# A Mamba block, two FFN kinds and attention on eight cores: first transfers alone, state 0's input product on VectorE, key squares in two buffers

## The chip, the cores and the metric

The kernel runs on the 8 cores of one Trainium2 chip, each with its own share of the batch and no exchange between them. The time is the device time of the slowest core, in microseconds. The engines of a core are TensorE (PE in the rows, PEld its weight loads), VectorE (DVE), ScalarE (ACT), GpSimd (POOL) and SyncE (SP); transfers are issued from SyncE (SPq) and, a few at the start, from ScalarE (ACTq).

## The reference, cut to what matters

Four blocks, each added to x (4 x 512 x 512) through a gate tanh(g). The first is a selective-state-space block over the context, gated by SiLU of the normalised x:

```python
x = x + tanh(g_xattn[0]) * mamba(ctx_1024, layernorm(x))      # below
x = x + tanh(g_ffn[0])   * top1_of_2_experts(layernorm(x))    # 2 x 2048 hidden, leaky square
x = x + tanh(g_xattn[1]) * attention(layernorm(x), ctx_1024)  # 16 heads, rms-normed q and k
x = x + tanh(g_ffn[1])   * top4_of_16_experts(layernorm(x))   # 16 x 352 hidden, SiLU-gated

# mamba(hidden, z):
u = silu(conv4(in_proj_w @ hidden) + conv_b)
dt_lo, B, C = split(x_proj_w @ u)                 # 16, 16 and 16 rows
delta = softplus(dt_proj_w @ dt_lo + dt_proj_b)   # 512 channels
for t in range(512):                              # for each of 16 states n
    state = state * exp(delta[t] * A) + (delta[t] * u[t]) * B[t]
    y[t]  = sum_n state * C[t]
y = (y + D * u) * silu(z)
```

## The kernel before, in words

Each core takes 256 of the 512 tokens of one batch row (the recurrence needs all 512). Matrices in fp32 are multiplied in three passes of rounded parts: `hi` is the rounding to fp32r (made by ScalarE, now and then by VectorE), `lo` the rest (made by GpSimd for the front weights and by VectorE for the back weights), and TensorE adds hi x hi, hi x lo and lo x hi (`passes`, issued at L273). The program is written engine by engine with semaphores; the order on each engine is the order in the text, and there is no scheduler.

**Start.** SyncE issues the context (`ctx_feat`, two halves of 256 KB into `CTX_RAW`), weights 0 (`front(0)`, 512 KB), the whole x of the row (`x_nat`, 1 MB), weights 1 and 2, and later ones as buffers come free. ScalarE's queue issues small columns, `in_proj` (two halves of 256 KB) and two small matrices. TensorE warms up with products of the identity (`keep_clock`, L530), then computes `in_proj` (L538) half by half. ScalarE pads its result (L879), VectorE adds the convolution's earlier taps (L1152), ScalarE applies SiLU and rounds weights 0 and 1 in between (`front_high`, L831). Then come `x_proj` (L550), seven more products of the identity, `dt_proj` (L555) and softplus: ScalarE's Abs, Exp and Ln and VectorE's `rounding_rest`, `relu_and_log` and `step_size` (L1183, L1177, L1188). VectorE normalises z (L1192) ahead of these. GpSimd makes the rest of weights 3 (L1468) and the products delta x u (L1512), four tiles of 128 channels.

**States.** 16 states, 4 tiles each. For each state VectorE multiplies delta x u with the B row for two tiles (L1216), GpSimd for the other two (L1507), ScalarE makes the decays (L953, one exponential a tile, in two PSUM banks `DA_BANK`), VectorE runs the four recurrences (L1228), GpSimd multiplies with the C row (L1530), TensorE sums into y (L587). B and C rows are fetched by SyncE (`input_row`, `output_row`). In the same time TensorE projects values and keys for the attention (`kv_unit`, units 0 to 31; 16 to 31 are the keys of heads 0 to 15) into banks 5 and 6, and ScalarE copies them out (`copy_kv`, L843 and L849). For a key it squares first (L848) into the one buffer `KSQ`, and TensorE sums the squares with a selecting matrix (`key_squares`, L512). `PER_STEP` gives the units of each state, `HIGH_AT` the state in which ScalarE rounds a next weight, `LOW_AFTER` when GpSimd makes its rest.

**Behind the states.** y is gated by SiLU(z) (L1241), transposed (L604) and added to x (L1245); layer norm, transposes (L524), then the FFN's 32 hidden tiles (`hidden`, `project`). While they run VectorE normalises the 16 keys (`normalise_key`, L1255), one at each tile in `KEY_AT`; their scales are fetched in pairs (`key_norms`, 512 KB, on SyncE's queue). Then the queries and the attention, head by head (`scores`, `transpose_p`, `attend`, `out_project`; the keys' parts by `key_high`, L1329, and `key_low`, L1545), and last the 44 tiles of the 16 experts.

Which unit goes before which wait is what the change touches; the lines are:

## Time and profile before

| | |
|---|---|
| median of 3 runs | 583.47 us (583.11 to 592.92) |
| the profiled execution | 581.48 us |
| its span, slowest core (6) | 579.6 us; all cores 573.4 to 579.6 |
| TensorE busy | 539.6 us, 93% of the span |
| VectorE busy | 416.5 us, 72% |
| GpSimd busy | 365.8 us, 63% |
| ScalarE busy | 345.8 us, 60% |
| transfers | 81.72 MB, 141 GB/s in the mean |

In time: the start until about 43 us, the states until about 141, the FFN from 153 to 253, the attention to 380, the experts to the end. A busy TensorE is not TensorE at its peak, as matmuls are pipelined and their ends are modelled.

### The profile page before, as it was taken

The page shows a single profiled execution, that of the slowest core. Times are in us where ns is not written, and L with a number is a line of the kernel's source. Part 1 is how long each engine was busy: PE and PEld are TensorE (multiplying, and loading weights), DVE is VectorE, ACT ScalarE, POOL GpSimd, SP SyncE. Part 2 cuts the span into 40 slices and gives each one's busy share as a digit, 9 for nine tenths or more (in the row PEclk, how much of TensorE's full clock was granted, in tenths as well). Part 3 has the DMA queues.
Part 4 walks back from the last instruction along what each step waited for, and adds up shares of the span by engine and source line. Part 5 has one row for each costly group of instructions (what it writes and reads, how often), then busy time and mean ns, then how long its engine had stood idle before and what let it go on. Part 6 is the DMA issues. An engine that isn't in the chain of part 4 may idle for free.

```text
span 579.6 us, 8794 instructions; the slowest of 8 cores (573.4 to 579.6 us)
## 1 busy us (share of the span) xinstructions
PE 539.6 (93%) x3012; PEld 429.3 (74%) x3012; DVE 416.5 (72%) x664; ACT 345.8 (60%) x660; POOL 365.8 (63%) x256
## 2 busy tenths in 40 slices
PE   6888989988888999978999998989999999999997
PEld 3355634333587999866788887778999999999996
DVE  1777998978479878976888788855565555655564
ACT  2887666677456656545758686644545545455451
POOL 0669999898045464544586868507676776767761
PEclk8989999989999999999899999999999999999999
DMA  8273334431264777552224312124544654554540
GB/s 235 72 165 89 102 92 99 91 118 48 80 191 182 249 252 249 189 182 74 74 79 140 130 54 109 38 74 146 189 186 171 209 191 151 212 183 170 194 146 36
DMA packets 26444, 81.72 MB, mean 141 GB/s; under 512 B 3121, under 2 KB 5313, under 8 KB 26274
## 3 DMA queue, kind: packets, MB, share of 16 engines
q1 hardware_dynamic: 25808, 80.47, 42.7%
q10 hardware_dynamic: 594, 0.71, 0.5%
q8 instruction: 24, 0.39, 0.3%
q14 instruction: 18, 0.15, 0.1%
HBM read 80.01 MB, written 1.16 MB: 140 GB/s over the span
## 4 chain that ended last, share of the span: by engine, by line
PE 44%; DVE 6%; issue 3%; ACT 2%; POOL 1%; DVEq 0%; ACTq 0%
PE bank L273 42%; PE bank L710 1%; DVE p_lo L1402 1%; DVE arena L1369 1%; DVE nb L1358 1%; DVE k_parts L1329 0%; ACT f_hi L831 0%; DVE bn L1119 0%; PE bank L688 0%; POOL f_lo L1476 0%; ACT p_hi L1067 0%; DVE rr L1365 0%; ACT xn_hi L859 0%; ACT bank L1035 0%; DVE arena L1344 0%
## 5 line engine op out<-in xcount | busy, mean ns | idle before, releaser
L1476 POOL TENSOR_TENSOR f_lo<-f_raw,f_hi 128x512 fp32r<-128x512 f32 x124 | 183.7, 1501 | 124.6 <-ACT f_hi L831 124.6
L273 PE MATMUL bank<-xn_hi,f_hi 128*128 128x256 f32 x472 | 133.3, 283 | 1.8 <-POOL f_lo L1476 1.1
L273 PE MATMUL bank<-xn_hi,f_lo 128*128 128x256 f32 x472 | 133.3, 283 | 0.0
L273 PE MATMUL bank<-xn_lo,f_hi 128*128 128x256 f32 x472 | 132.5, 283 | 0.0
L273 PE MATMUL bank<-b_hi,k_parts 128*128 128x512 f32 x304 | 107.3, 394 | 6.2 <-DVE k_parts L1276 5.6
L1115 DVE TENSOR_TENSOR b_lo<-arena,b_hi 128x512 fp32r<-128x512 f32 x76 | 81.7, 1075 | 41.4 <-ACT b_hi L837 41.3
L273 PEld LDWEIGHTS bank<-xn_hi,f_hi 128*128 128x128 f32 x472 | 90.3, 191 | 7.0 <-issue 1.7
L273 PEld LDWEIGHTS bank<-xn_lo,f_hi 128*128 128x128 f32 x472 | 89.9, 191 | 2.7
L273 PEld LDWEIGHTS bank<-xn_hi,f_lo 128*128 128x128 f32 x472 | 90.3, 191 | 0.0
L1228 DVE TENSOR_TENSOR_SCAN arena<-bank,arena 128x512 f32<-128x512 f32 x64 | 73.2, 1204 | 8.4 <-ACT bank L953 7.9
L831 ACT ACTIVATE f_hi<-f_raw 128x1024 fp32r<-128x1024 f32 x70 | 73.4, 1053 | 0.1
L837 ACT ACTIVATE b_hi<-arena 128x512 fp32r<-128x512 f32 x92 | 58.0, 630 | 24.4 <-PE bank L273 14.1
L273 PEld LDWEIGHTS bank<-b_hi,k_parts 128*128 128x128 f32 x304 | 57.4, 189 | 18.1 <-DVE b_lo L1115 7.5
L1097 ACT ACTIVATE arena<-bank 128x256 f32<-128x256 f32 x44 | 16.9, 384 | 83.4 <-PE bank L273 83.4
L273 PE MATMUL bank<-b_lo,k_parts 128*128 128x512 f32 x152 | 60.0, 395 | 0.0
L1442 DVE TENSOR_TENSOR bank<-bank,arena 128x256 f32<-128x256 f32 x44 | 19.0, 433 | 53.1 <-PE bank L273 49.0
L953 ACT ACTIVATE bank<-arena,neg_a 128x512 f32<-128x512 f32 x64 | 43.2, 691 | 19.1 <-DVE arena L1228 19.1
L1530 POOL TENSOR_TENSOR arena<-arena 128x512 f32<-128x512 f32 x31 | 39.1, 1277 | 7.9 <-DVE arena L1228 3.3
L1507 POOL TENSOR_TENSOR arena<-arena 128x1024 f32<-128x1024 f32 x16 | 38.0, 2377 | 0.9
L587 PE MATMUL bank<-arena,ident 128*128 128x512 f32 x64 | 31.5, 612 | 0.7 <-DVE arena L1235 0.6
L1549 POOL TENSOR_TENSOR v_parts<-values,v_parts 128x512 fp32r<-128x512 f32 x16 | 20.6, 1290 | 18.0 <-ACT v_parts L1010 17.9
L273 PEld LDWEIGHTS bank<-b_lo,k_parts 128*128 128x128 f32 x152 | 28.8, 190 | 3.2
(213 smaller groups left out, 1039.7 us busy)
## 6 DMA issues: line engine op xcount, KB each, us to landing
arena<-w_back SPq DMA_DIRECT2D x46, 512.0 KB, 4.8
f_raw<-w_gu SPq DMA_DIRECT2D x44, 512.0 KB, 4.1
f_raw<-w_fc SPq DMA_DIRECT2D x16, 512.0 KB, 6.1
f_raw<-w_kv SPq DMA_DIRECT2D x8, 512.0 KB, 7.5
arena<-bc_dram SPq DMA_DIRECT2D x16, 256.0 KB, 4.7
arena<-rk_dram SPq DMA_DIRECT2D x8, 512.0 KB, 6.1
f_raw<-w_q SPq DMA_DIRECT2D x8, 512.0 KB, 4.8
arena<-bc_dram SPq DMA_DIRECT2D x16, 128.0 KB, 5.1
```

Of the source, the lines that this page charges most:

```text
L273: ins = pe.matmul(out, w, m, start=first and n == 0, stop=last and n == len(terms) - 1)
L587: pe.matmul(bank[Y_BANK + pair][:], ident[:], prod[n % 2][:, pair * PAIR:(pair + 1) * PAIR, :], start=False, stop=n == NS - 1)\
L831: act.activation(front_parts(i)[0][:], f_raw[:, i % RAWS, :], ACT.Copy).then_inc(s_fh, 1)
L837: act.activation(b_hi[:, i % 2, :], b_raw[i % 4], ACT.Copy).then_inc(s_bh, 1)
L953: act.activation(decays(r), unit(DELTA + m), ACT.Exp, scale=neg_a[:, m * NS + n:m * NS + n + 1]).then_inc(s_da, 1)
L1115: dve.tensor_tensor(b_lo[:, i % 2, :], b_raw[i % 4], b_hi[:, i % 2, :].bitcast(F32), ALU.subtract).then_inc(s_blo, 1)
L1228: dve.tensor_tensor_scan(state, decays(r), state, 0.0, ALU.mult, ALU.add).then_inc(s_scan, 1)
L1442: dve.tensor_tensor(gated(), bank[4 + t % 3][:, HALF:T], half(SILU_G, t % 2), ALU.mult).then_inc(s_gt, 1)
L1476: ins = pool.tensor_tensor(lo[:, n], f_raw[:, i % RAWS, n], hi[:, n].bitcast(F32), ALU.subtract)
L1507: pool.tensor_tensor(units(STATE + KD * (j + 1) - k, k), units(DU + KD - k, k), rows, ALU.mult).then_inc(s_inp, 1)
L1530: pool.tensor_tensor(prod[n % 2][:, m:m + PAIR, :], units(STATE + KD * (n % 2) + m, PAIR)[:, :, HALF:T], rows, ALU.mult)\
L1549: pool.tensor_tensor(v_parts[:, 1, :, :], values[:, :, h * HD:(h + 1) * HD], v_parts[:, 0, :, :].bitcast(F32), ALU.subtract)\
```

## The change

- SyncE waits for the context and `in_proj` before it issues weights 0 and what follows; it no longer fetches B row 0 in full.
- State 0's input product is made by VectorE alone, in two parts with two recurrences after each (`pool_tiles(0)` is 0). The normalisation of z goes from VectorE to GpSimd.
- The squares of keys go to two buffers (`SQUARES`); TensorE sums the squares of key h - 2 ahead of the projection of key h.
- ScalarE's weight roundings in the states go between the first and second decay of the next state, those of state 0's copies one behind each decay; the last rounding stands ahead of SiLU.
- The second warm-up has 4 instead of 7 products. z's scale is computed between the two Abs.
- y is transposed in two pairs into banks 3 and 4, xn into banks 0 and 1.
- The key products move to other FFN tiles (`KEY_AT`), and in the attention `key_high(1)` goes ahead of `row_bias(0, 1)`.

```diff
+SQUARES = (KSQ, 12)
+        def yt_bank(t):
+            return bank[DA_BANK + t]
         def pool_tiles(n):
-            return 2
+            return 2 if n else 0
-        KEY_AT = [5 + 13 * h // 8 for h in range(HEADS)]
+        KEY_AT = [6 + 7 * h // 5 for h in range(HEADS)]
@@ sync
             for k in range(KC):
                 sp.dma_start(unit(CTX_RAW + k), ctx_feat[:, k, :]).then_inc(s_ci[k], 16)
+            for k in range(KC):
+                sp.wait_ge(s_ci[k], 32)
             front(0)
...
+            input_row(1)
             for n in range(2):
-                input_row(n)
                 output_row(n)
@@ tensor
             def kv_units(us):
                 for u in us:
+                    if u - GROUPS * KV >= 2:
+                        key_squares(u - GROUPS * KV - 2)
                     kv_unit(u)
-                    if u - GROUPS * KV >= 1:
-                        key_squares(u - GROUPS * KV - 1)
...
-            keep_clock(7, bank[4])
+            keep_clock(4, bank[4])
...
+            for pair in range(PAIRS):
+                pe.wait_ge(s_yg, (pair + 1) * PAIR)
+                for t in range(TOK):
+                    for m in range(pair * PAIR, (pair + 1) * PAIR):
+                        ins = pe.transpose(yt_bank(t)[:, m * P:(m + 1) * P], yg[:, m, t * P:(t + 1) * P], ident[:])
+                    if pair == PAIRS - 1:
+                        ins.then_inc(s_yt, 1)
+            first_key = GROUPS * KV
+            key_squares(late_units[0] - first_key - 2)
+            kv_unit(late_units[0])
             for t in range(TOK):
-                for m in range(KD):
-                    pe.wait_ge(s_yg, KD)
-                    ins = pe.transpose(bank[t][:, m * P:(m + 1) * P], yg[:, m, t * P:(t + 1) * P], ident[:])
-                ins.then_inc(s_yt, 1)
-            first_key = GROUPS * KV
-            kv_unit(late_units[0])
-            key_squares(late_units[0] - first_key - 1)
-            for t in range(TOK):
-                transpose_xn(0, t, bank[2 + t])
+                transpose_xn(0, t, bank[t])
+            key_squares(late_units[1] - first_key - 2)
             kv_unit(late_units[1])
-            key_squares(late_units[1] - first_key - 1)
...
             hidden(0)
+            key_squares(late_units[2] - first_key - 2)
             kv_unit(late_units[2])
@@ scalar
-                    if h >= 1:
-                        act.wait_ge(s_ssq, h)
-                    act.activation(unit(KSQ), ..., ACT.Square).then_inc(s_ksq, 1)
+                    if h >= 2:
+                        act.wait_ge(s_ssq, h - 1)
+                    act.activation(unit(SQUARES[h % 2]), ..., ACT.Square).then_inc(s_ksq, 1)
...
                     act.activation(decays(r), unit(DELTA + m), ACT.Exp, ...).then_inc(s_da, 1)
-                    if n == 0 and m == 1:
-                        copy_kv(2)
-                    if m == 1:
-                        held = step_units[n - 1][1:] if n >= 1 else range(3, BEFORE_SCAN)
-                        for u in held:
+                    if n == 0:
+                        for u in ((), (2,), (3,), (4, 5))[m]:
                             copy_kv(u)
-                        if not held:
-                            extras(n)
-                if n == NS - 1:
-                    act.preload_act_table(ACT.Silu)
-                    ...
-                for u in step_units[n][:1]:
-                    copy_kv(u)
-                if held:
-                    extras(n)
+                    elif m == 0:
+                        if n - 1 in HIGH_AT:
+                            front_high(HIGH_AT[n - 1])
+                    elif m == 1:
+                        for u in step_units[n - 1][n > 1:]:
+                            copy_kv(u)
+                    elif m == KD - 1:
+                        if n == NS - 1:
+                            front_high(HIGH_AT[n])
+                            act.preload_act_table(ACT.Silu)
+                            ...
+                        copy_kv(step_units[n][0])
@@ vector
-            dve.wait_ge(s_rz, 1)
-            for m in range(KD):
-                dve.tensor_scalar(z[:, m, :], unit(X_NAT + m)[:, HALF:T], ..., ALU.subtract, ALU.mult).then_inc(s_zn, 1)
...
+            dve.wait_ge(s_du, PAIR)
+            scan_inputs(0).then_inc(s_in0, 1)
+            dve.wait_ge(s_in0, 1)
+            for m in range(PAIR):
+                scan(0, m)
+            dve.wait_ge(s_du, KD)
+            scan_inputs(0, PAIR).then_inc(s_in, 1)
+            dve.wait_ge(s_in, 1)
+            for m in range(PAIR, KD):
+                scan(0, m)
...
             query_sums(1, 0)
+            key_high(1)
             row_bias(0, 1)
             normalise(0, (0,))
-            key_high(1)
@@ gpsimd
+            pool.wait_ge(s_rz, 1)
+            for m in range(KD):
+                pool.tensor_scalar(z[:, m, :], unit(X_NAT + m)[:, HALF:T], ..., ALU.subtract, ALU.mult).then_inc(s_zn, 1)
             front_low(ROUNDED_BY_DVE)
             for m in range(KD):
                 delta_u(m)
             pool.wait_ge(s_du, KD)
-            pool.wait_ge(s_zn, KD)
-            scan_inputs(0)
```

## Rows read from the trace of the kernel before

**Rows 1.** The page's head: span of the slowest core, range over the cores
```profile
span 579.6 us, 8794 instructions; the slowest of 8 cores (573.4 to 579.6 us)
```

**Rows 2.** Timeline, core 6: start, us, engine, line, what; idle before and its releaser
```profile
0.74 0.85 SPq L410 DMA_DIRECT2D arena<-ctx_feat  x2
...
8.60 8.83 PE L538 MATMUL bank<-arena 128*128 128x512 f32 x16 [4.04 <-DMA arena<-in_proj]
...
13.38 1.06 ACT L874 ACTIVATE p_hi<-arena 128x1024 fp32r<-128x1024 f32 x1 [6.82 <-DMA arena<-in_proj]
...
14.95 0.60 ACT L879 ACTIVATE arena<-bank 128x512 f32<-128x512 f32 x1 [0.52 <-PE bank L538]
```

**Rows 3.** Timeline, core 5: TensorE and ScalarE at the start
```profile
6.64 7.25 PE L538 MATMUL bank<-arena 128*128 128x512 f32 x16 [2.08 <-DMA arena<-in_proj]
...
11.40 0.60 ACT L879 ACTIVATE arena<-bank 128x512 f32<-128x512 f32 x1
```

**Rows 4.** Windows, core 6: stretch, us, PE busy (count), granted clock, DMA share, GB/s
```profile
8.00:12.00 4.00, 3.40 (x4) 0.59 0.99 303
...
2.00:16.00 14.00, 9.96 (x26) 0.88 0.89 267
```

**Rows 5.** Timeline, core 6: ScalarE rounds weights 1
```profile
21.96 1.05 ACT L831 ACTIVATE f_hi<-f_raw 128x1024 fp32r<-128x1024 f32 x1
```

**Rows 6.** Timeline, core 6: from the second warm-up to delta x u
```profile
26.35 1.83 PE L530 MATMUL bank<-ident 128*128 128x128 f32 x14
...
27.42 0.63 ACT L912 ACTIVATE k_parts<-arena 49x512 fp32r<-49x512 f32 x1 [0.48 <-DVE arena L1168]
...
31.70 1.38 DVE L1192 TENSOR_SCALAR arena<-arena,mv,rz 128x256 f32<-128x256 f32 x4 [2.71 <-ACT rz L927]
...
33.76 2.38 POOL L1468 TENSOR_TENSOR q_lo<-f_raw,q_hi 128x1024 fp32r<-128x1024 f32 x1 [3.18 <-DVE q_hi L1195]
...
36.93 1.27 POOL L1512 TENSOR_TENSOR arena<-arena 128x512 f32<-128x512 f32 x1 [0.79 <-PE bank L559]
```

**Rows 7.** Core 6, states: VectorE's input product, its waits for decays (47 to 165 us), two
```profile
L1216 DVE TENSOR_TENSOR arena<-arena,bank x16: 1195/1195/1215, 41.5 to 135.2; 128x1024 f32<-128x1024 f32 x16
...
DVE arena L1228 <- ACT bank L953: 7.9, 4, 3.1
...
48.22 2.34 DVE L1228 TENSOR_TENSOR_SCAN arena<-bank,arena 128x512 f32<-128x512 f32 x2 [3.09 <-ACT bank L953]
...
118.28 4.57 DVE L1228 TENSOR_TENSOR_SCAN arena<-bank,arena 128x512 f32<-128x512 f32 x4 [2.38 <-ACT bank L953]
```

**Rows 8.** Timeline, core 6: a square sum, the copy behind it, a weight rounding
```profile
95.91 1.03 PE L512 MATMUL bank<-arena,sel 128*16 128x512 f32 x2
...
97.03 0.60 ACT L848 ACTIVATE arena<-bank 128x512 f32<-128x512 f32 x1 [2.28 <-PE bank L512]
...
116.54 1.06 ACT L831 ACTIVATE f_hi<-f_raw 128x1024 fp32r<-128x1024 f32 x1
```

**Rows 9.** Timeline, core 1: state 0's third recurrence
```profile
48.70 2.34 DVE L1228 TENSOR_TENSOR_SCAN arena<-bank,arena 128x512 f32<-128x512 f32 x2 [4.61 <-ACT bank L953]
```

**Rows 10.** Timeline, core 6: SiLU of z
```profile
140.79 1.06 ACT L965 ACTIVATE arena<-arena 128x1024 f32<-128x1024 f32 x1
```

**Rows 11.** Waits, core 6, 165 to 250 us: total us, times, longest
```profile
ACT b_hi L837 <- DMA arena<-w_back: 5.1, 2, 4.0
...
PE bank L273 <- DVE k_parts L1276: 3.8, 4, 1.5
```

**Rows 12.** One line, core 6: key products, ns min/median/max, first and last start
```profile
L1255 DVE SCALAR_TENSOR_TENSOR keys<-keys,gqk,arena x16: 730/926/1799, 175.0 to 244.0; 128x512 f32<-128x512 f32 x16
```

**Rows 13.** Timeline, core 6: key 1 ahead of its scores
```profile
271.52 0.69 DVE L1358 TENSOR_REDUCE nb<-bank 128x1 f32<-128x512 f32 x1 [0.26 <-PE bank L273]
...
272.99 0.42 DVE L1329 CAST k_parts<-keys 128x512 fp32r<-128x512 f32 x1
...
274.80 1.12 PE L273 MATMUL bank<-k_parts,q_hi 128*128 128x512 f32 x2 [1.96 <-POOL k_parts L1545]
```

More of the change, by code:

```diff
@@ L352, in pool_tiles @@
         def pool_tiles(n):
-            return 2
-        KEY_AT = [5 + 13 * h // 8 for h in range(HEADS)]
-        def pool_inputs(n):
-            return sum(pool_tiles(s) > 0 for s in range(n + 1))
+            return 2 if n else 0
+        KEY_AT = [6 + 7 * h // 5 for h in range(HEADS)]
         step_units = []
@@ L1501, in scan_inputs @@
                 j = n % 2
-                pool.wait_ge(s_bb[j], 16 * sum(pool_tiles(i) > 0 for i in range(j, n + 1, 2)))
+                pool.wait_ge(s_bb[j], 16 * ((n - 1) // 2 + 1))
                 if n >= 2:
```

63 lines of the change are left out of this document (30 added, 33 removed).

## The prediction

> **What bounds it.** I read the page first: the slowest core, 6, spans 579.6 us, and the eight cores lie between 573.4 and 579.6 [rows 1]. Its execution took 581.48 us, 1.9 more than the span; the median of the three runs is 583.47, 2.0 above that execution. I sum against the profiled execution and carry the difference over to the median.
>
> The chain of waits reaches back only to 252 us, so the stages before it are read from the timeline, engine by engine. There are four that matter. **The start**: TensorE's first product waits 4.04 us for `in_proj` and starts at 8.60; ScalarE's rounding of the context waits for the second half until 13.38; the first padding starts at 14.95 [rows 2]. Everything up to the recurrences hangs on that padding. Core 5 shows the same start undisturbed: 6.64, and 11.40 [rows 3]. **The sixteen states**: VectorE runs without a gap, except four waits for ScalarE's decays, 7.9 us together [rows 7]. **The FFN and the experts**: TensorE is the bound, with short waits. **The attention's entry**: TensorE waits 1.96 us for the keys' rounding rest [rows 13]. In the experts, the last stage, TensorE runs without a pause, and what is won ahead of them is kept.
>
> **Part 1, first transfers alone.** In the first 16 us the sixteen DMA engines move 267 GB/s [rows 4], and `in_proj` shares them with weights and x. The transfers that now go alone are 1 MB of context and `in_proj` and 0.18 MB of small ones, 1.23 million bytes: 4.6 us at that rate, so 2.0 + 4.6 = 6.6 us for the last. The first half should be there at about 5.4 (an estimate: later than 4.6, where the warm-up ends, and earlier than core 5's 6.64, which had the weights beside it). From first product to padding core 5 needs 11.40 - 6.64 = 4.76 us, core 6 6.35, since its granted clock was 0.59 from 8 to 12 us [rows 4]; that stretch followed the wait of 4.04 us, and core 5's followed one of 2.08 and kept its pace. With a wait under 1 us I take core 5's pace: padding at 10.2, **-4.75 us** (ends: -3.55, core 5's own time, and -5.6, halves there at 4.6).
>
> What it costs: the weights and x start some 1.7 us after the 6.6 (the context was issued at 0.74 [rows 2] and moves from about 2.0 on, where I let the window begin; the issue itself comes on top). Rounding weights 1 takes place at 21.96 [rows 5], then at 17.2; 0.5, 1 and 0.5 MB of weights 0, x and weights 1 from 8.3 on at 267 GB/s are there at 16.2. It is hidden with 1.0 us to spare; without that cover it would cost what it is late. The Trainium skill, "DMA: Bandwidth & Descriptors", section "Anatomy of one DMA", speaks against such holding back: each transfer carries a fixed cost of about 2.0 us, and a serial wait pays it again. By it the weights would begin at 8.7 and weights 1 land at 16.6: the same sum, with less to spare.
>
> **Part 2, up to the first recurrence.** The warm-up ahead of the step sizes' products ends at 28.18, while its input is ready at 27.42, when ScalarE rounds it [rows 6]. Fourteen records take 1.83, eight 1.05: the products start 0.75 earlier. VectorE loses the four normalisations (1.38) ahead of the rounding rests, but then waits for ScalarE's exponentials, so only the warm-up's part counts: **-0.8** (0 to -1.5). GpSimd takes them over. No row has this operation there. Half of its 128x512 product, which takes 1.27 [rows 6], is 0.64, four are 2.5; ends 0.35 each (VectorE's own) and 1.27. It has 3.18 us of waiting ahead of its weight rest and 0.79 ahead of the first product [rows 6], 4.0 in all: hidden. At 1.27 each it is 1.1 late, which the step sizes still cover. SP's issue order for rows 0 and 1 only loses one transfer that nobody reads any more.
>
> **Part 3, state 0.** VectorE waits 3.09 us before the state's third recurrence [rows 7], because ScalarE copies four projections before that decay, and 4.61 on core 1 [rows 9]. Now each copy stands after one more decay, and the second half of the input product is VectorE's: 1.20 [rows 7]. 3.09 - 1.20 = **-1.85** (ends -1.0, when a decay is late behind a copy, and -3.1, core 1's case).
>
> **Part 4, the other states.** The wait before state 12 is 2.38 [rows 7], with a weight rounding of 1.06 between copy and decay [rows 8]. That moves behind the first decay, where it delays the second: 0.5 of it comes back. For the squares I expect nothing. The copy at 97.03 waited for TensorE's square sum at 95.91 [rows 8], but TensorE was then working without a pause, and the change puts the older sum ahead of the projection: the projection ends when the sum used to, and the copy starts as before. The last wait follows the one before 12; half of its 1.0 may go. **-1.0** in all (0 to -4.8, all but state 0's).
>
> **Part 5, the tail of the states.** The last weight rounding (1.06) now stands between the last decay and the table load for SiLU, which ended at 141.85 [rows 10], just before the gate's first product: 1.0 later. Transposing by pairs gives some 0.6 back: +0.4. One square sum more lies behind the first hidden product, where TensorE works without a pause: 1.03 for two records, 0.95 net [rows 8]. **+1.35** (0 to +2).
>
> **Part 6, keys' products.** TensorE waits four times for the activations' rest in the FFN, 3.8 us in all [rows 11]. One is right after tile 5's key product, one at tile 29's; both tiles lose theirs. I take **-1.0** (-2.1 to +1). The key products take from 730 to 1799 ns [rows 12]. The Trainium skill, "SBUF — State Buffer", section "SBUF: two separate sides", says that VectorE's operations with two SBUF inputs and GpSimd's exclude each other for a whole instruction. By it the products at tiles 6, 7 and 8 could each be late by 1.07, the row's spread: +1.
>
> **Part 7, attention.** Key 1's cast stood at 272.99, behind a row maximum that started at 271.52; it moves ahead of that. GpSimd's rest follows it, and TensorE's wait of 1.96 ended on that rest [rows 13]. Up to 1.47 is won, less VectorE's 0.42 for the cast ahead of the maximum: **-1.2** (-0.5 to -2.3, if TensorE also keeps its pace).
>
> **Sum**: -4.75 - 0.8 - 1.85 - 1.0 + 1.35 - 1.0 - 1.2 = -9.25. Profiled execution 581.48 - 9.25 = 572.2; median 583.47 - 9.25 = **574.2 us**, 1.6% less.
>
> **Rivals.** *The two buffers do free the copies*: all waits for decays after state 0 go, 4.8 instead of 1.0: 570.4. For it: the copy ahead of state 9 is put down to a square sum; against it: TensorE went from that sum's predecessor to it without waiting, so only the order of its work changes [rows 8]. 0.20.
> *The clock stays low at the start*: core 6's 6.35 from product to padding instead of 4.76, +1.6: 575.8. For it: core 6 had the low clock just there [rows 4]; against: core 5, after a wait of 2.08, did not pay for it [rows 3]. 0.15.
> *The hold gives less*: the first half comes only at 6.64 (+1.2) and weights 1 are 1.0 late: 576.4. 0.15.
> *Slower*: in the FFN, SP queues the key rows (512 KB) ahead of the back weights; ScalarE already waits 5.1 us for those in two waits, the longest 4.0 [rows 11]. With key products packed more tightly, and cores in step since the start no longer scatters them, each of the sixteen pairs could come late. From 0.6 each (9.25 / 16) the gain is gone; at 1.4 each it is +22.4: 596.6. Against it: two late pairs of sixteen. 0.04.
> My sum: 0.46.
>
> **Numbers.** Two per cent of the median, 11.7 us, is about what a measurement of this kernel can tell from no change: that is below 571.8 or above 595.1. The first rival lies below, and of my own case's spread (some 3 us either way) about a seventh: faster 0.25; slower 0.04; within 0.71. The range takes in the first rival and the third, with their terms' ends: 569.5 to 578.5; each side leaves about a tenth out.
>
> **What would show it.** First product near 5.4 and padding near 10.2 with a granted clock of 1.0; first recurrence 5.5 earlier; the wait in state 0 gone; waits of 1.4 and about 1.9 left before states 9 and 12 (if they are gone, the first rival is right); SiLU 1 us later against the last recurrence; the wait on GpSimd ahead of head 1's scores nearly gone. It is wrong if ScalarE waits for weights near 17 us, or if GpSimd's normalisations delay the first recurrence.

## The result, and the profile after

The changed kernel took 576.6 to 577.5 us where the kernel before, in the same rounds, took 582.2 to 583.5: a ratio of 0.990 [0.988, 0.992], 1.0% less. The prediction said 574.2, with a range of 569.5 to 578.5. (Two of the changed kernel's five executions, at 618 and 622 us, showed cores at a lower clock and are left out of the ratio.) A second comparison gave 0.988 [0.984, 0.992]. The profiled execution took 577.21, against 581.48.

```profile
span 575.2 us, 8782 instructions; the slowest of 8 cores (567.8 to 575.2 us)
```

Since the slowest core is another one each time (6 before [rows 1], 7 now), I compare all eight cores by stage. Each number below is the mean over the cores of one profiled execution; a stage ends where the next milestone's first record starts in the timeline.

| stage | before | predicted change | after | change |
|---|---|---|---|---|
| start to first padding | 14.09 | -4.75 | 13.82 | -0.3 |
| to first recurrence | 27.83 | -0.8 | 26.99 | -0.8 |
| states, to first x addition | 102.04 | -1.85 - 1.0 + 0.4 | 99.35 | -2.7 |
| norm and FFN, to its x addition | 107.28 | -1.0 + 0.95 | 106.50 | -0.8 |
| attention, to its x addition | 126.28 | -1.2 | 126.47 | +0.2 |
| experts, to the end | 199.1 | 0 | 199.1 | 0 |
| sum | 576.6 | -9.25 | 572.2 | -4.4 |

One profile of each kernel is a small sample. Over all executions without such cores the mean core of the changed kernel spans 571.6 us (8 executions, 570.1 to 572.5), that of the kernel before 577.5 (26 executions, 576.6 to 579.1): 5.9 less, which fits the ratio, where the two profiles show 4.4. The profile before is one of the shortest of its kind. So the stages' changes in the table are good to some tenths, not better: six profiles with the changed start (the changed kernel twice, experiments 3, 4, 5 and 8) have their padding at 12.9 to 13.8, 13.5 in the mean, where the table has 13.82.

**The start** is where the expected gain is missing. The timeline of core 6 after, first TensorE, then ScalarE, then SP's queue; the columns are start, duration, engine, line, what, and the idle time before it with its releaser:

```profile
7.67 8.83 PE L542 MATMUL bank<-arena 128*128 128x512 f32 x16 [3.11 <-DMA arena<-in_proj]
...
8.38 1.06 ACT L881 ACTIVATE p_hi<-arena 128x1024 fp32r<-128x1024 f32 x1 [1.92 <-DMA arena<-in_proj]
14.02 0.60 ACT L886 ACTIVATE arena<-bank 128x512 f32<-128x512 f32 x1 [4.58 <-PE bank L542]
...
8.38 0.33 SPq L383 DMA_DIRECT2D f_raw<-w_kv  x1
```

Read these against [rows 2]. The second half of context and `in_proj` now lands at 8.38 instead of 13.38, five microseconds earlier. The padding gains nothing from that: it stands 6.35 us behind the first product, exactly as before, and the sixteen records take 8.83 us, exactly as before. ScalarE used to wait for the transfer, now it waits 4.58 for TensorE. So the late second half had been hidden behind a slow TensorE. The windows of the same core (stretch, us, then busy time and count of PE, PEld, DVE, ACT and POOL, then granted clock, DMA share, GB/s):

```profile
5.00:7.00 2.00, 0.00 (x0) 0.00 (x0) 1.11 (x7) 1.45 (x2) 0.00 (x0) 1.00 0.66 152
7.00:8.00 1.00, 0.33 (x1) 0.30 (x2) 0.00 (x0) 0.00 (x0) 0.00 (x0) 1.00 0.35 123
8.00:9.00 1.00, 1.00 (x2) 0.32 (x1) 0.00 (x0) 0.62 (x1) 0.00 (x0) 0.60 0.09 34
9.00:10.00 1.00, 1.00 (x3) 0.44 (x2) 0.00 (x0) 0.44 (x1) 0.48 (x1) 0.50 0.36 55
10.00:11.00 1.00, 1.00 (x3) 0.48 (x2) 0.00 (x0) 0.00 (x0) 1.00 (x1) 0.50 0.86 250
```

Two things are seen here. From 9 to 11 us the granted clock is at its lower level, 1.2 GHz, after the wait of 3.11. And the transfers, once alone, do not run at the 267 GB/s of [rows 4]: 152, then 123. The first half came only at 7.67 (7.25 on the mean of the cores, 7.65 before).

The other cores show the same in the pace of their products. Core 5's sixteen records take 10.08 us; core 4, whose half landed first, takes 7.13:

```profile
8.33 10.08 PE L542 MATMUL bank<-arena 128*128 128x512 f32 x16 [3.77 <-DMA arena<-in_proj]
...
6.38 7.13 PE L542 MATMUL bank<-arena 128*128 128x512 f32 x16 [1.82 <-DMA arena<-in_proj]
```

Core 5's start split at 14.30 us (TensorE alone: busy time, records, granted clock, DMA share, GB/s):

```profile
9.35:14.30 4.95, 4.95 (x7) 1.00 0.73 184
14.30:18.40 4.10, 4.10 (x10) 1.00 0.90 266
```

Up to 14.30 its records start 0.85 us apart, behind it 0.43, and the column says 1.00 in both. It says so because core 5's trace has no clock record before 14.3 us, and a stretch without a record reads 1.00; the first record, 1.00, begins just where the pace doubles. On core 6 the 0.85 stands in the windows of 0.50. By their pace, then, core 5's slow products ran at 1.2 GHz too. Core 4's first record begins at 5.1, before its first product, and all its products run 0.43 apart. Whether the clock was up when the products began decides the pace, and a short wait is no guarantee: core 7 waited 1.93 us, hardly more than core 4's 1.82, had no clock record before 12.5 and took 7.64 us from first product to padding, core 4 only 4.65.

**Up to the first recurrence**, core 6, TensorE, GpSimd, VectorE:

```profile
25.41 1.16 PE L534 MATMUL bank<-ident 128*128 128x128 f32 x8
...
30.10 4.82 POOL L1525 TENSOR_SCALAR arena<-arena,mv,rz 128x256 f32<-128x256 f32 x4
34.89 2.39 POOL L1477 TENSOR_TENSOR q_lo<-f_raw,q_hi 128x1024 fp32r<-128x1024 f32 x1
...
39.77 1.22 DVE L1215 TENSOR_TENSOR arena<-arena,bank 128x1024 f32<-128x1024 f32 x1 [0.38 <-POOL arena L1521]
```

The warm-up's six records less show (1.16 against the 1.83 of [rows 6]). GpSimd's normalisations took 1.2 us each, my upper end and not the 0.64 of the sum, and the chain behind them makes VectorE wait 0.38.

**The states**, core 6, VectorE's recurrences and its gate, and ScalarE's SiLU:

```profile
88.93 2.34 DVE L1221 TENSOR_TENSOR_SCAN arena<-bank,arena 128x512 f32<-128x512 f32 x2 [0.99 <-ACT bank L956]
91.48 2.34 DVE L1221 TENSOR_TENSOR_SCAN arena<-bank,arena 128x512 f32<-128x512 f32 x2 [0.21 <-ACT bank L956]
96.40 4.57 DVE L1221 TENSOR_TENSOR_SCAN arena<-bank,arena 128x512 f32<-128x512 f32 x4 [1.47 <-ACT bank L956]
114.67 1.22 DVE L1221 TENSOR_TENSOR_SCAN arena<-bank,arena 128x512 f32<-128x512 f32 x1 [1.17 <-ACT bank L956]
116.16 3.45 DVE L1221 TENSOR_TENSOR_SCAN arena<-bank,arena 128x512 f32<-128x512 f32 x3 [0.26 <-ACT bank L956]
...
137.53 1.06 ACT L971 ACTIVATE arena<-arena 128x1024 f32<-128x1024 f32 x1
...
138.67 1.51 DVE L1250 TENSOR_TENSOR arena<-bank,arena 128x256 f32<-128x256 f32 x4 [1.04 <-ACT arena L971]
```

State 0's wait (3.06 to 4.75 on the eight cores, [rows 7, 9]) is gone on all of them. The wait of 2.38 before state 12 [rows 7] has become 1.17 + 0.26. Core 6 has a new one of 0.99 + 0.21 earlier; four others have 0.65 in state 1 instead. VectorE's gate waits 1.04 for the SiLU, as predicted. On core 7 something else stands at the same place; VectorE, then GpSimd:

```profile
135.35 3.59 DVE L1244 TENSOR_TENSOR arena<-arena 128x512 f32<-128x512 f32 x1
...
134.67 1.28 POOL L1485 TENSOR_TENSOR f_lo<-f_raw,f_hi 128x512 fp32r<-128x512 f32 x1
135.89 2.50 POOL L1485 TENSOR_TENSOR q_lo<-f_raw,q_hi 128x512 fp32r<-128x512 f32 x2
```

VectorE's last product with C took 3.59 us; on core 1 it took 0.86. Its record ends at 138.94, 0.55 after GpSimd's rests end at 138.39. Without that core 7 would not be the slowest: its states take 101.48, no other core's above 99.8, and core 2 ends 0.5 us before it.

**The attention**, core 6: VectorE's casts of keys 1 and 2, GpSimd's rest of the back weights beside the second, and TensorE's waits:

```profile
264.39 0.43 DVE L1338 CAST k_parts<-keys 128x512 fp32r<-128x512 f32 x1 [0.24 <-PE bank L278]
...
270.11 1.11 DVE L1338 CAST k_parts<-keys 128x512 fp32r<-128x512 f32 x1
...
269.66 1.28 POOL L1566 TENSOR_TENSOR b_lo<-arena,b_hi 128x512 fp32r<-128x512 f32 x1 [3.48 <-ACT b_hi L844]
...
266.42 0.70 PE L278 MATMUL bank<-k_parts,q_hi 128*128 128x512 f32 x2 [0.71 <-DVE arena L1378]
270.30 1.19 PE L278 MATMUL bank<-p_hi,v_parts 128*128 128x256 f32 x8 [1.14 <-DVE arena L1353]
271.88 1.10 PE L278 MATMUL bank<-p_lo,v_parts 128*128 128x256 f32 x4 [0.40 <-DVE p_lo L1411]
```

The wait of 1.96 on GpSimd [rows 13] is gone; waits on VectorE stand in its place: 0.71, 1.14 and 0.40, of which only a 0.56 at the second's place was there before (core 0). On six cores the stage takes 126.1 to 126.2, as on most cores before (126.0 to 126.3, core 5 126.5, core 6 127.3); cores 1 and 7 take 127.9 and 127.1, and why stays open.

Key 1's cast takes 0.43 at its new place, as at its old. It is key 2's, in the same place of the text as before, that now takes 1.11. Before, on core 0, VectorE's cast of key 2 and GpSimd's rest:

```profile
274.02 0.56 DVE L1329 CAST k_parts<-keys 128x512 fp32r<-128x512 f32 x1
...
273.04 1.27 POOL L1555 TENSOR_TENSOR b_lo<-arena,b_hi 128x512 fp32r<-128x512 f32 x1 [1.96 <-ACT b_hi L837]
```

In both the cast's record ends 0.27 to 0.28 us after GpSimd's (271.22 and 270.94 above, 274.58 and 274.31 here). Counted on core 0 from TensorE's last product ahead of its wait, key 2's cast now begins at 4.79 instead of 5.23 us and ends at 5.90 instead of 5.79.

### The profile page after: what moved, and what is told of

It reads as the page before. It is cut to its first block, busy times and chain, and to the rows that moved or that the text cites. A ratio compares the mean times of both kernels' runs of the same rounds, so it can differ in the third digit from the quotient of the medians.

```text
span 575.2 us, 8782 instructions; the slowest of 8 cores (567.8 to 575.2 us)
## 1 busy us (share of the span) xinstructions
PE 542.3 (94%) x3006; PEld 431.5 (75%) x3006; DVE 419.0 (73%) x661; ACT 344.9 (60%) x660; POOL 370.6 (64%) x259
## 3 DMA queue, kind: packets, MB, share of 16 engines
HBM read 79.74 MB, written 1.16 MB: 141 GB/s over the span
## 4 chain that ended last, share of the span: by engine, by line
PE 43%; DVE 7%; issue 3%; ACT 2%; POOL 0%; DVEq 0%; ACTq 0%
PE bank L278 42%; DVE p_lo L1411 1%; DVE arena L1378 1%; PE bank L717 1%; DVE nb L1367 1%; DVE k_parts L1338 1%; ACT f_hi L838 0%; DVE bn L1122 0%; PE bank L695 0%; POOL f_lo L1485 0%; DVE rr L1374 0%; DVE arena L1353 0%; DVE ssq_q L1344 0%; ACT p_hi L1070 0%; ACT xn_hi L866 0%
## 5 line engine op out<-in xcount | busy, mean ns | idle before, releaser
L1485 POOL TENSOR_TENSOR f_lo<-f_raw,f_hi 128x512 fp32r<-128x512 f32 x124 | 186.3, 1522 | 123.6 <-ACT f_hi L838 123.6
L1118 DVE TENSOR_TENSOR b_lo<-arena,b_hi 128x512 fp32r<-128x512 f32 x76 | 83.2, 1095 | 36.8 <-ACT b_hi L844 36.6
L844 ACT ACTIVATE b_hi<-arena 128x512 fp32r<-128x512 f32 x92 | 57.9, 630 | 21.9 <-PE bank L278 13.5
L1516 POOL TENSOR_TENSOR arena<-arena 128x1024 f32<-128x1024 f32 x15 | 35.7, 2379 | 0.9
```

Of the source, the lines that this page charges most:

```text
L844: act.activation(b_hi[:, i % 2, :], b_raw[i % 4], ACT.Copy).then_inc(s_bh, 1)
L1118: dve.tensor_tensor(b_lo[:, i % 2, :], b_raw[i % 4], b_hi[:, i % 2, :].bitcast(F32), ALU.subtract).then_inc(s_blo, 1)
L1485: ins = pool.tensor_tensor(lo[:, n], f_raw[:, i % RAWS, n], hi[:, n].bitcast(F32), ALU.subtract)
L1516: pool.tensor_tensor(units(STATE + KD * (j + 1) - k, k), units(DU + KD - k, k), rows, ALU.mult).then_inc(s_inp, 1)
```

## The experiments

All are edits of the changed kernel. "Mean" is over the eight cores.

**1. Without the hold.** SP's two waits on the context's semaphores are taken out:

```diff
-            for k in range(KC):
-                sp.wait_ge(s_ci[k], 32)
```

> The changed kernel without SyncE's wait for the context and in_proj ahead of weights 0; all else as changed. Theory 1 (the hold gives nothing that TensorE can use: its first product started at 6.4 to 8.3 us with it and at 6.6 to 8.6 without): first product 6.6 to 8.6 us, first padding 13.5 to 15.5 in most cores, as with the hold; the second half of in_proj comes at 10 to 13 instead of about 8, still hidden behind the first half's slow products; time 577 +-2. Rival (my prediction's step, the hold is worth 4.75 us): padding 4 us later than with the hold, time 581.

Measured: no ratio (the lowest of five executions took 576.57). The first product started at 7.75 on the mean and the padding at 14.5. The six profiles with the hold have 7.0 and 13.5 in the mean (6.55 to 7.25 and 12.9 to 13.8). So the hold is worth about 1 us, by one profile without it, not 4.75.

**2. A longer warm-up**, so that TensorE doesn't pause ahead of its first product:

```diff
-WARM_START, WARM_NORM, WARM_QUERIES = 6, (11, 14), 4
+WARM_START, WARM_NORM, WARM_QUERIES = 16, (11, 14), 4
```

> The changed kernel with 16 instead of 6 warm-up products of the identity ahead of in_proj (20 records of 0.12 us more, so TensorE is busy to about 7 us instead of 4.56). Theory 1 (the slow products after the idle stretch set the padding, not the data): the products behind it start 0.43 us apart instead of 0.85, padding at first product plus 4.8, that is 11.5 to 12.5 instead of 14.0; time 2 us less, 575. Rival (the arrival of data sets it, the second half above all): padding stays at 14 and the time at 577.

Measured: padding at 12.2 on the mean, 1.6 earlier, and only 4.6 us behind the first product on every core. Yet the kernel took 585.1 to 589.5, ratio 0.997 [0.991, 1.003]. On all eight cores the granted clock stood at 0.81 from about 12 us until 175, with 0.50 for 3 to 7 us of it between 29 and 37, and ScalarE's copies, behind TensorE's slower products, kept VectorE waiting (2.34 us ahead of two states).

**3. The last weight rounding early**, back behind state 15's second decay:

> The changed kernel with the last weight rounding of the states (weights 9) behind state 15's second decay, where it was before the change, instead of ahead of SiLU. Theory: from the last recurrence's end to x's first addition 1.0 us less on the cores where VectorE waited 1.03 us for SiLU, and VectorE's last product with the C row takes 0.86 us on all cores; in the changed kernel it took 3.59 us on core 7, beside GpSimd's two halves of weights 9. Time 1 to 2.5 us less, 575.5. Rival (SiLU and the product are hidden by the last sum on TensorE and by GpSimd's own product): nothing moves.

Measured: no ratio (the lowest execution took 575.88). From first recurrence to first x addition, cores with the same waits ahead of them: 98.7 against 99.25, and 97.65 against 98.25. The rounding's late place costs 0.55 to 0.6 us; the wait for SiLU was gone.

**4. Key 1's cast at its old place**, behind head 0's first normalisation:

> The changed kernel with key 1's cast back behind the first row's normalisation. Theory (the cast's move won TensorE's wait ahead of head 1's scores and gave it back behind them): the span from x's second addition to its third (the attention) stays at 126.1 us within 0.3, the wait ahead of head 1's scores is 1.96 again; time unchanged. Rival (my prediction's step): the attention takes 1.2 us more, time 578.5.

Measured: 0.985 [0.959, 1.012], unclear; the attention took 126.2 on the mean (126.5 with the change, 126.3 before), and the waits of 1.96 on GpSimd and 0.56 on VectorE were back. Key 2's cast took 0.41 to 0.58 again, as before; with the change it takes 1.11 on all eight cores. The cast's new place is worth nothing.

**5. Squares in one buffer**, the square sums behind the next projection, as before the change:

```diff
-SQUARES = (KSQ, 12)
+SQUARES = (KSQ, KSQ)
...
-                    if h >= 2:
-                        act.wait_ge(s_ssq, h - 1)
+                    if h >= 1:
+                        act.wait_ge(s_ssq, h)
```

> The changed kernel with the squares of K in one buffer again, and each square sum behind the next projection as before; all else as changed. From first recurrence to first x addition the changed kernel takes 98.2 to 99.8 us (101.5 on core 7), against 102.0 in the kernel before. Theory 1 (the prediction's): the second buffer is worth nothing among the states, since the older sum then stands ahead of the projection. The waits before states 9 and 12 stay within 0.2 us of the changed kernel's 1.18 and 1.18 + 0.26, that stretch stays at 99.3 on the mean, and the stretch from first hidden product to the FFN's end (98.4) loses up to 0.95 us, since one square sum less stands there: 0 to 1 us faster than the changed kernel. Theory 2 (rival): the buffer frees ScalarE's copies, and it is what made the states 1.2 us shorter than predicted. Waits of 1.4 and 2.4 us return before states 9 and 12, and on some cores one of 1.0 in the last states; the stretch takes 101 us or more: 1 to 2 us slower.

Measured: 0.989 [0.981, 0.997], like the changed kernel. VectorE on core 6:

```profile
93.81 4.57 DVE L1220 TENSOR_TENSOR_SCAN arena<-bank,arena 128x512 f32<-128x512 f32 x4 [1.43 <-ACT bank L955]
112.34 1.23 DVE L1220 TENSOR_TENSOR_SCAN arena<-bank,arena 128x512 f32<-128x512 f32 x1 [1.43 <-ACT bank L955]
```

1.43 twice, where cores of the changed kernel with the same pattern have 1.19 and 1.18: the step takes 0.5 off the states (98.71 against 98.21). Behind them the older order is the better one: 104.2 us from first x addition to the FFN's end on the best core, against 105.3. Neither theory had both halves; buffer and order together take as much in the FFN as they give in the states. Which of the two gives the 0.5 is not separated here.

**6. Warm-up of 10** in place of 16:

> The changed kernel with 10 warm-up matmuls at the start in place of 6; with 16 the products up to the first padding ran at full pace (4.6 us from first product to padding in place of 6.6 on the mean of eight cores), but the granted clock then stood at about 0.8 from 12 to 190 us on every core and the kernel took about 1.5% longer. Theory 1: the low clock afterwards is the answer to unbroken work at full pace from the start on; with 10 the engine still pauses 1 to 2 us before the first product, the clock stays at 1.00 after the start, and the products keep part of their pace: padding 0.5 to 1.5 us earlier than 13.82 on the mean, time 0.5 to 1 us less. Theory 2: what comes before the products hardly matters as long as there is a pause: padding at 13.8, no change. Theory 3: any more work at the start brings the low clock: 0.8 over a long stretch again, 5 us or more slower.

Measured: 1.002 [0.998, 1.006]. Padding at 11.5 on the mean, again 4.7 behind the first product; the low clock again on all eight cores of the profiled execution, between two stretches at the full one. Core 1:

```profile
10.00:12.00 2.00, 2.00 (x6) 0.95 (x5) 0.00 (x0) 1.28 (x3) 1.49 (x1) 0.95 1.07 297
12.00:20.00 8.00, 6.60 (x13) 2.08 (x11) 7.42 (x11) 6.74 (x13) 2.56 (x5) 0.81 0.81 233
...
50.00:150.00 100.00, 97.66 (x260) 48.19 (x259) 88.90 (x85) 64.93 (x106) 81.23 (x54) 0.81 0.32 94
...
165.00:173.00 8.00, 8.00 (x47) 7.25 (x46) 7.55 (x11) 4.42 (x11) 5.39 (x4) 0.81 0.79 262
174.00:190.00 16.00, 16.00 (x105) 14.55 (x104) 14.44 (x25) 11.15 (x26) 9.14 (x6) 1.00 0.70 232
...
200.00:300.00 100.00, 94.01 (x545) 80.78 (x544) 81.56 (x142) 60.03 (x128) 55.00 (x39) 0.97 0.47 156
```

Theory 3 holds. (The expectations here and in experiment 9 let the low clock end near 190 us; the rows have it end at 173 to 175, in experiment 7 at 170.) Of the 2.4 us won at the padding, only 0.2 are left at the first recurrence, and the states took 105.35 on the mean instead of 99.35.

**7. The first half alone.** The second half is issued when the first has landed, all of it by SP but `in_proj`'s first half:

```diff
             for k in range(KC):
                 sp.dma_start(unit(CTX_RAW + k), ctx_feat[:, k, :]).then_inc(s_ci[k], 16)
-            for k in range(KC):
+                if k:
+                    sp.dma_start(unit(IN_W + k), in_proj[:, k, :]).then_inc(s_ci[k], 16)
                 sp.wait_ge(s_ci[k], 32)
```

> The changed kernel, but the second half of context and in_proj is issued only when the first half has landed, both by SP, so that the first half (0.5 MB) has the DMA engines nearly alone. Theory 1 (what limits the first half is what shares the engines with it, and its own second half is that now): it lands well before 7.25 us (mean of eight cores), at about 6.0; the second half lands about 3.5 us later, near 9.5, which is about when TensorE, at the slow pace of 0.85 us for each product, asks for it: padding about 1 us earlier than 13.82 where the second half is in time. Theory 2 (the first half's time is the start of the transfers and the cores' common traffic, whatever else the queue holds): first product at 7.0 to 7.3, second half only at 10.5 to 11.5, padding at 14.5 to 15.5: 1 us slower.

Measured: first product at 5.29 on the mean (4.61 to 5.86), padding at 11.1. Theory 1 holds for the first half, and what kept it until 7.25 in the changed kernel was its own second half. The ratio is 0.993 [0.989, 0.997] all the same. In three of the eight executions behind it some cores fell to the low clock (580.3 to 583.1 us), among them the profiled one, with cores 0 and 1:

```profile
core 0: 579.1 us, clock 0.943
core 1: 575.9 us, clock 0.945
core 2: 569.7 us, clock 0.997
...
core 7: 565.3 us, clock 0.994
```

The other six lie between 565.3 and 570.4. The five executions without a core at the low clock took 574.6 to 576.9, with a mean core of 570.3 against the changed kernel's 571.6. So even there little more than 1 us is left of the 2.7 won at the padding; where the rest goes stays open. The same record on core 1 and on core 7:

```profile
4.61 7.68 PE L543 MATMUL bank<-arena 128*128 128x512 f32 x16
...
4.64 7.42 PE L543 MATMUL bank<-arena 128*128 128x512 f32 x16
```

Both went from the warm-up to the products without a pause, within 0.03 us of each other; one kept its clock and one did not. The one difference found is that core 1's first clock record begins at 4.6 us and core 7's at 5.1. A short wait did not guarantee the full pace here either: core 5 waited 0.26 us, had its first clock record at 7.6 and took 6.0 us to the padding.

**8. Experiments 3 and 4 together:**

> The changed kernel with two steps put back: the last weight rounding of the states stands behind state 15's second decay again, ahead of the last two, and key 1's cast behind head 0's first normalisation. The first alone shortened the stretch from first recurrence to first x addition by 0.55 us on cores with the same waits (98.7 against 99.25, 97.65 against 98.21); the second alone left the attention at 126.1 on most cores against 126.2 to 126.4. Theory 1: both add up, about 0.6 to 0.8 us faster than the changed kernel, ratio to the kernel before about 0.989. Theory 2: what the states win is lost again in the FFN, which waits for late back weights where the cores arrive earlier: no difference.

Measured: 0.992 [0.989, 0.995], no better than the changed kernel. Most cores have the 0.55 us, but core 4's states took 103.0. VectorE and GpSimd there:

```profile
135.66 4.44 DVE L1245 TENSOR_TENSOR arena<-arena 128x512 f32<-128x512 f32 x1
...
137.08 2.47 POOL L1486 TENSOR_TENSOR q_lo<-f_raw,q_hi 128x512 fp32r<-128x512 f32 x2
```

It is core 7's case again: the product's record ends at 140.10, 0.55 after GpSimd's rests, of which a third, at 135.85, stands ahead of these two.

**9. Four edits**: the first half alone, the last rounding early, a warm-up of 3, and GpSimd held back from its last weight rests:

```diff
+            pool.wait_ge(s_plast, 1)
             for i in range(FC_AT + 1, Q_AT + 2):
                 front_half(i, 0)
```

> The changed kernel with four edits: the second half of context and in_proj is issued behind the first (first product at 5.29 and padding at 11.1 on the mean when that was done alone, but two cores of eight, whose products followed the warm-up after 0.0 and 0.5 us, fell to a granted clock of 0.81 until about 190 us and took 576 and 579 us in place of 565 to 570); 3 warm-up matmuls at the start in place of 6; the last weight rounding of the states behind state 15's second decay (0.55 us less alone); and GpSimd begins the rests of weights 9 and on only when VectorE's last product with C is done, since VectorE's product took 3.59 and 4.44 us in place of 0.86 on two cores where GpSimd's rests stood beside it. Theory 1: the low clock comes from TensorE's unbroken work since 1.6 us; with half the warm-up there is a pause of 1 us or more before the first product on every core, so all cores keep their clock, and no core has a stretch from first recurrence to first x addition above 99.3: padding at 11.5 to 12.5, spans of 564 to 570 on all cores, ratio to the kernel before 0.978 to 0.985. Theory 2: the products then run at half pace more often (7.6 us from first product to padding instead of 5.8) and eat what the earlier half won: padding at 12.9 or later, ratio 0.985 to 0.99. Theory 3: the low clock depends on when the products run at full pace, not on the warm-up: one or more cores fall to it again, and the slowest takes 575 or more.

Measured: 0.989 [0.987, 0.991], 574.6 to 577.7 us. No core at the low clock (but none of the kernel before had it on this chip either), and no core's states above 99.15 us. But the padding came at 12.84: on every core the first products ran at the slow pace (6.9 us from the first product to the padding), as Theory 2 has it; no core has a clock record before 8.2 us. On five cores another cover went, the one that Part 1 named: weights 1 now land late. Core 6, ScalarE and TensorE:

```profile
19.74 1.06 ACT L839 ACTIVATE f_hi<-f_raw 128x1024 fp32r<-128x1024 f32 x1 [1.54 <-DMA f_raw<-w_kv]
...
21.33 2.78 PE L555 MATMUL bank<-arena,xpw 128*49 128x512 f32 x6 [1.36 <-ACT arena L901]
```

**10. As 9, with a single warm-up matmul:**

> As the run with four edits, but with a single warm-up matmul at the start in place of 3. Theory 1 (the warm-up is what sets the pace of the first products): from first product to padding at least 7.5 us on every core, padding near 12.9 on the mean, 0.5 to 1 us slower than with 3; no core at a low granted clock. Theory 2 (the pace follows something that the warm-up of 3 or 6 does not change): as with 3, within 0.3 us.

Measured: 0.991 [0.988, 0.994], padding at 12.82, 6.85 behind the first product. Between 1 and 3 there is no difference (Theory 2); no core fell to the low clock, on the same chip as in experiment 9.

**11 and 12. Six edits (9, with 4 and 5), and the changed kernel once more:**

> The changed kernel with six edits: second half of context and in_proj issued behind the first, 3 warm-up matmuls in place of 6, last weight rounding of the states early, GpSimd's last weight rests behind VectorE's last product with C (these four together gave a ratio of 0.989 [0.987, 0.991] and spans of 568 to 576), and in addition the squares in one buffer with the square sums where they were before, and key 1's cast at its old place. Squares back alone: the stretch from first recurrence to first x addition 0.5 us longer (98.71 against 98.21 on cores with the same waits), the stretch from there to the FFN's end 105.8 on the mean against 106.5. Theory 1: TensorE's work in the FFN bounds that stretch, so one square sum less there is worth 0.95 us, the states lose 0.5: 0.3 to 0.5 us less than with the four edits; with the cast back no core takes above 127.3 us in the attention (127.9 in the four-edit run's slowest): ratio about 0.987. Theory 2: the slowest core is set by late back weights in the FFN (100.5 and 102.6 us on two cores against 97.3), whatever the squares do, and the later those come the less the rest matters: no difference to the four edits, 0.989 to 0.991.

> The changed kernel itself once more, beside the run of six edits, so that the two stand in one comparison. It gave 0.990 [0.988, 0.992] at first. All theories: 0.988 to 0.992. Theory 1 of the six edits: theirs lies 0.2 to 0.4% below it. Theory 2: the same within the intervals. Of the collision on core 7 (VectorE's last product with C 3.59 us beside GpSimd's weight rests), the theory that it is a matter of where the two happen to meet expects another core, or none, to show it this time; the theory that core 7 differs expects it there again.

Measured: 0.989 [0.984, 0.994] and 0.988 [0.984, 0.992]. No version beats the changed kernel by what a comparison can tell. The collision of experiment 8 is absent from the changed kernel's second profile, so it is no property of core 7. What set the slowest core there is the FFN: 104.1 us from first hidden product to its x addition on core 0, against 97.3 on cores 3 and 7. Core 0's waits, 165 to 250 us, and the longest of them:

```profile
ACT b_hi L844 <- DMA arena<-w_back: 12.0, 5, 4.4
...
168.82 0.63 ACT L844 ACTIVATE b_hi<-arena 128x512 fp32r<-128x512 f32 x1 [4.42 <-DMA arena<-w_back]
```

## Why the prediction was right in its range and wrong in its largest term

**Part 1 (-4.75, measured -0.3) failed**, in two steps. "The first half should be there at about 5.4": it came at 7.25. I had divided bytes by the rate of a full set of queues; with nothing behind them the last transfers ran at 123 to 152 GB/s, and the first half shared the engines with the second until it landed. Experiment 7 shows both: alone, it is there at 5.29. And "with a wait under 1 us I take core 5's pace": the wait stayed at 2.7 us on the mean, and the first products kept the slow pace of [rows 2], 6.57 us from first product to padding against 6.44 before. The rule itself is wrong as well: what decides is whether the clock was up when the products began, and cores with waits of 1.93 us here and 0.26 in experiment 7 found it low. The prediction also took the second half's arrival, 13.38 in [rows 2], as something that the padding hangs on. The products had been so slow that it was hardly missed. Two of my rivals, the low clock and the late first half, both came true; singly they were priced at +1.6 and +1.2, together 2.8 of the 4.45 missing. The first half came later still than the rival's 6.64, and some 0.9 is the base: the term starts from core 6's 14.95, where the mean core stood at 14.09.

The fixed cost of a held-back transfer was not what decided. In experiment 7 the four 256 KB transfers took 2.4 to 4.6 us each from issue to landing, 3.4 in the mean; by the 267 GB/s of [rows 4] the bytes of a pair are 2.0 of that, so by this estimate 1.4 are left for what is fixed. The second half landed at 9.1 instead of 8.2 (means): the serial wait cost 0.9. The Trainium skill ("DMA: Bandwidth & Descriptors", "Anatomy of one DMA") puts the fixed cost at about 2.0 us, a figure for transfers that GpSimd issues; these are SyncE's and ScalarE's, and the estimate from their rows is lower.

**Part 2 (-0.8) held in its size, in part by luck**, with its sign of danger: at 1.2 us each the normalisations delay VectorE by 0.38, where I had said that the step sizes would cover them. The stage still came out at -0.8, since more was won than the warm-up that I had counted. On core 6, counted from the padding, the step sizes' products start 0.67 earlier, but VectorE is through with the step sizes 1.2 earlier. The 0.5 between them, which I had put at nothing, and the 0.38 nearly cancel.

**Part 3 and Part 4 with the SiLU of Part 5 (-2.45, measured -2.7) held.** State 0's wait went as said. Before state 9 it stayed (1.2 to 1.5 for 1.44), before state 12 it fell to 1.43 in all on core 6 and to 1.2 on the others, below the 1.9 expected; the wait of 1.03 before state 14, on three cores, is gone. The squares' second buffer with the new order of the sums, which I had put at nothing, is worth 0.5 in the states (experiment 5): the first rival had a mechanism, at an eighth of its size. The SiLU's delay was 0.55 to 0.6 instead of 0.4 (experiment 3). In three of eight profiles of changed kernels without the longer warm-up and without GpSimd's hold (the changed kernel twice, experiments 1, 3, 4, 5, 7 and 8) the collision of VectorE's last product with GpSimd's rests struck, four cores of 64, for 2.5 to 3.6 us; of the kernel before, none of eight cores had it, which is too few to say that it can't. I had not seen it. The Trainium skill, "SBUF — State Buffer", section "SBUF: two separate sides", states the rule: a VectorE operation with two SBUF inputs and a GpSimd one exclude each other for the whole instruction. The trace agrees: the product of 0.86 us took 3.59. I weighed it for the key products, where on core 6 the longest is 1.725 and the median fell from the 0.926 of [rows 12] to 0.744; it bit at the product with C. The traces add that VectorE can lose two turns in a row (core 7) and three (core 4 in experiment 8). Experiments 9, 10 and 11, where GpSimd's rests come only behind the product, had no such case on 24 cores.

**Part 6 with Part 5's square sum (-0.05, measured -0.8)**: on the best core the stage went from 105.75 to 105.3; with the squares back it is 104.2. So the square sum took 1.1 (predicted 0.95), and about 1.6 is left for the step with the keys' products (predicted 1.0). No run puts `KEY_AT` back alone, so the 1.6 is a remainder; what speaks for it is the row that the term was read from, TensorE's waits for the activations' rest on core 6, 3.8 us in four [rows 11], which is now

```profile
PE bank L278 <- DVE k_parts L1285: 1.4, 2, 1.0
```

The rest of the mean is late back weights, which come and go: the stretch from first hidden product to the FFN's end spans 97.8 to 101.3 before, 97.3 to 101.0 after and 97.3 to 104.1 in the second profile. The slower rival named this place. It takes single cores, not all sixteen pairs, and costs the slowest core up to 6.8 us in one profile.

**Part 7 (-1.2, measured +0.2) failed** at the step "up to 1.47 is won, less VectorE's 0.42": it took the time won ahead of head 1's scores as kept. The wait on GpSimd did go, from 1.96 to 0.71, 1.25 won. But VectorE, whose queue holds the same work in the same stretch, was then what TensorE waited for. On core 0, counted from TensorE's last product ahead of the wait, head 0's product with the values begins at 4.98 instead of 5.42 us: 0.44 is left. The next step takes that too. VectorE comes to key 2's cast 0.44 earlier, while GpSimd is still at its rest of the back weights; the cast takes 1.11 us instead of 0.56, and TensorE waits 0.40 for the probabilities' rest (L1411) behind it. Experiment 4 shows it by the opposite: with the cast at its old place key 2's cast is back at 0.41 to 0.58, and the stage takes the same time on most cores, within 0.1 us.

The forecast missed by 3 us: 4.5 and 1.4 of the start and the attention, less 1.0 of the states and the FFN, make 4.9 on the mean core; the ratio is 1.4 us better than the mean core's 4.4, as the profiled execution before was one of the shortest of its kernel (mean core 576.6 against 577.5 over all). The measured time lies inside the range because the range is wide, not because its largest term held: of the 4.75 hardly anything came.

## What to carry over

Before a transfer is made earlier, find how long its consumer would still take: two engines that wait at the same point hide each other, and the releaser named is only the last one. A transfer that should come sooner must be kept apart from its own second half as well as from the rest. When an engine is made to arrive earlier, ask what the other engines are doing at that moment. Read TensorE's pace from the distance of its records where the clock column may lack a record. And in a kernel whose time is the slowest of eight cores, a collision that strikes one core in sixteen decides as much as a gain on all of them.

## What the runs showed of the hardware

**More warm-up can lower the clock, and for long.** With 16 or 10 warm-up matmuls at the start (a pause of at most 1.6 us behind it, the products then at full pace), the granted clock fell from 1.00 to 0.81 at 11 to 13 us on every core of the profiled executions and came back at 173 to 175 us. That is neither of the two levels, 1.2 and 2.4 GHz, but between them. The kernel's later, denser stretches ran at 0.97 to 1.00.

A core that goes through this has a mean clock of 0.94 over its span, and by that mean the executions without a trace can be counted, those included that the ratios leave out. It is always both cores of a pair (0 and 1, 2 and 3, 4 and 5, 6 and 7) that have 0.95 or less (in some executions far less), never one alone. With 16 warm-up matmuls it was 40 pairs of 40 in ten executions, against 19 of 52 for the kernel before on the same chip. With 10 it was 26 of 40. With 6, on the chip of the run with 10: 12 of 88 for the kernel before, 2 of 44 for experiments 5 and 8, and 8 of 40 for experiment 7, where the products follow sooner. With 3 and 1 it was none in experiments 9 and 10, but there the kernel before had none either; on the chip of experiment 11, with 3, it was 8 of 32, against 8 of 44 for the kernel before. So 16 bring it on every time and 10 make it far more frequent; that fewer than 6 prevent it is not shown. What exactly sets it off stays open: cores 1 and 7 of experiment 7 had nearly the same start.

The Trainium skill, "TensorE: Matmul & The Clock Gate", "Part 1: The HAM clock gate", tells of a peak-current limiter that takes a whole die to 13/16 of the clock. The level agrees, 13/16 being 0.81; the scope does not in experiment 7, where cores 2 and 3 of the same die kept 0.997.

**A granted clock of 1.00 in a window can be a missing record**: core 5's products stood 0.85 us apart up to 14.3 us and 0.43 behind it, with 1.00 in both windows and no clock record before 14.3.

**VectorE beside GpSimd**: a product of 0.86 us took 3.40 to 4.44 on four cores, each time until 0.55 us after GpSimd's last rest. A cast with a single input waits too: 0.42 us alone, 1.11 on all eight cores beside GpSimd's rest of the back weights, each time until 0.28 us after it.
